# Masked attention in one core: pairs of heads written out, three PSUM banks in turn, and sums copied in another order

**Trace summary.** One profiled execution on the slowest core, in us unless ns is written; L12 is line 12 of the kernel. 1 busy time (PEld: TensorE's weight loads), 2 busy tenths in 40 slices (PEclk: granted clock), 3 DMA queues, 4 the chain that ended last, 5 costly groups with the idle time before them and its releaser, 6 DMA issues.

```text
span 3241.0 us, 49178 instructions
## 1 busy us (share of the span) xinstructions
PE 3107.0 (96%) x14500; PEld 2513.5 (78%) x14500; DVE 1992.7 (61%) x3574; ACT 1600.2 (49%) x3188; POOL 1288.9 (40%) x1004
## 2 busy tenths in 40 slices
PE   6999999999999789999999999999999999999998
PEld 4788888888888567777777777877777777777786
DVE  6212313411211388877878778878887887788875
ACT  4210212211111066666666666666666666666665
POOL 4000001100000156555555556556565555565654
PEclk9999999999999799999999999999999999999999
DMA  4545735634433634333433234324433443344330
GB/s 141 167 128 146 221 115 138 185 117 102 141 116 96 142 79 107 77 72 72 97 86 71 66 85 98 78 66 96 94 72 69 95 90 72 68 96 90 72 72 21
DMA packets 352207, 325.17 MB, mean 100 GB/s; under 512 B 276225, under 2 KB 276225, under 8 KB 339713
## 3 DMA queue, kind: packets, MB, share of 16 engines
q1 hardware_dynamic: 352000, 323.02, 40.4%
HBM read 205.52 MB, written 117.44 MB: 100 GB/s over the span
## 4 chain that ended last, share of the span: by engine, by line
PE 56%; DVE 6%; issue 3%; DMA 0%; ACT 0%; DVEq 0%; SPq 0%; ACTq 0%
PE rows L1207 11%; PE max L1142 8%; PE scores L1175 7%; PE acc L1193 7%; PE acc L1189 7%; PE acc L1191 7%; PE scores L1170 7%; DVE o_full L1111 2%; DVE part_max L1063 1%; PE scores L1173 1%; PE side L1152 1%; DVE inv L1090 1%; DVE inv L1097 1%; DVE p_low L860 0%; DVE wo_l L1081 0%
## 5 line engine op out<-in xcount | busy, mean ns | idle before, releaser
L860 POOL TENSOR_TENSOR p_low<-probs,p_high 128x512 fp32r<-128x512 f32 (+2 forms) x960 | 1216.0, 1278 | 884.8 <-ACT p_high L996 815.0
L992 ACT ACTIVATE probs<-scores 128x512 f32<-128x512 f32 (+3 forms) x1280 | 684.0, 534 | 633.0 <-PE scores L1175 620.8
L1063 DVE TENSOR_REDUCE part_max<-max 128x1 f32<-128x512 f32 (+3 forms) x1280 | 764.5, 601 | 206.9 <-PE max L1142 176.5
L996 ACT ACTIVATE p_high<-scores 128x512 fp32r<-128x512 f32 (+3 forms) x1280 | 680.3, 531 | 0.0
L1142 PE MATMUL max<-k,q 128*128 128x512 f32 (+3 forms) x1280 | 483.5, 379 | 84.7 <-DVE part_max L1063 66.7
L418 DVE TENSOR_TENSOR stage_l<-proj,stage_h 128x512 fp32r<-128x512 f32 x192 | 132.0, 689 | 692.4 <-ACT stage_h L410 651.9
L410 ACT ACTIVATE stage_h<-proj 128x512 fp32r<-128x512 f32 x192 | 114.5, 598 | 830.2 <-PE proj L341 435.4
L1175 PE MATMUL scores<-q,k 128*128 128x512 f32 (+3 forms) x1280 | 490.8, 383 | 0.0
L1170 PE MATMUL scores<-q,k 128*128 128x512 f32 (+3 forms) x1280 | 472.7, 369 | 0.3 <-ACT p_high L996 0.3
L1193 PE MATMUL acc<-p_low,v 128*128 128x512 f32 (+3 forms) x1280 | 469.2, 367 | 0.0
L1189 PE MATMUL acc<-p_high,v 128*128 128x512 f32 (+3 forms) x1280 | 467.3, 365 | 0.9 <-DVE p_low L860 0.6
(11 more groups left out here) (93 smaller groups left out, 4322.2 us busy)
## 6 DMA issues: line engine op xcount, KB each, us to landing
qk_h<-stage_h SPq DMA_DIRECT2D x128, 256.0 KB, 2.6
qk_l<-stage_l SPq DMA_DIRECT2D x128, 256.0 KB, 3.0
q<-qk_h SPq DMA_DIRECT2D x64, 512.0 KB, 4.9
k<-qk_h SPq DMA_DIRECT2D x64, 512.0 KB, 6.8
xs<-xT SPq DMA_DIRECT2D x40, 512.0 KB, 4.9
w_raw<-wqk SPq DMA_DIRECT2D x32, 512.0 KB, 4.0
v_h<-stage_h SPq DMA_DIRECT2D x64, 256.0 KB, 2.6
v_l<-stage_l SPq DMA_DIRECT2D x64, 256.0 KB, 3.1
```

The source lines that it names most:

```text
L860: eng.tensor_tensor(p_low[:, n % 4, part], probs[:, n % 4, part], p_high[:, n % 4, part].bitcast(F32), ALU.subtract).then_inc(done, 1)
L992: nc.scalar.activation(probs[:, n % 4, 0:cols], scores[n % 2][:, 0:cols], ACT.Exp, scale=SCALE).then_inc(exp_done, 1)
L996: nc.scalar.activation(p_high[:, n % 4, 0:cols], scores[n % 2][:, 0:cols], ACT.Exp, scale=SCALE).then_inc(high_act, 1)
L1063: nc.vector.tensor_reduce(part_max[:, s % 2, at, m:m + 1], max_bank[n % 2][:, 0:cols], AX.X, ALU.max).then_inc(max_read, 1)
```

**Timings so far.**

- time, median of 3 runs: 3242.12 us (3242.05 to 3242.49)
- the profiled execution: its own time: 3242.84 us
- the profiled execution: its span: 3241.0 us
- TensorE matmul busy: 3107.0 us, 96%
- VectorE busy: 1992.7 us, 61%
- ScalarE busy: 1600.2 us, 49%
- GpSimd busy: 1288.9 us, 40%
- mean granted TensorE clock: 0.987

**Task.**

```python
def _masked_attention(xf, Wq, Wk, Wv, lookahead):       # xf: [2, 2048, 1024]
    q = jnp.einsum('bnd,hed->bhne', xf, Wq)             # 8 heads of 64
    k = jnp.einsum('bnd,hed->bhne', xf, Wk)
    v = jnp.einsum('bnd,hed->bhne', xf, Wv)
    s = jnp.einsum('bhqe,bhke->bhqk', q, k) * scale
    mask = i[:, None] <= i[None, :] if lookahead else i[:, None] >= i[None, :]
    s = jnp.where(mask, s, jnp.finfo(s.dtype).min)
    return jnp.einsum('bhqk,bhke->bhqe', jax.nn.softmax(s), v)

o = jnp.concatenate([o_lb, o_la], axis=1).reshape(B, T * F, D)
out = jnp.einsum('bnd,od->bno', o, Wo).reshape(B, T, F, D)
# x is [2, 16, 128, 1024]; _gn normalizes 32 groups of channels
return x + attention(_gn(x), ...)
```

**Change tried.** It does three things in `attend`. All 16 pairs of heads are written out, so that all indices and counts are constants. The max units and the shift rows take three PSUM banks in turn, in the order in which they are computed; before, the max units took two in turn, and the shift rows had one of their own. And ScalarE's copy of the sums out of PSUM writes them in the order (a j r) of the division's output instead of (r j a), so that the division's two products read both of their inputs in order.

```diff
         scores = [bank(f"scores{n}") for n in range(2)]
-        max_bank = [bank(f"max{n}") for n in range(2)]
+        turning = [bank(f"turning{n}") for n in range(3)]
         acc = [bank(f"acc{n}") for n in range(2)]
-        side = bank("side")
...
         def pairs(eng, body):
 
-            body(0, LB, LB)
-            with eng.Fori(1, PAIRS // 2 - 1) as i:
-                body(i, LB, LB)
-            body(PAIRS // 2 - 1, LB, LA)
-            body(PAIRS // 2, LA, LA)
-            with eng.Fori(PAIRS // 2 + 1, PAIRS - 1) as i:
-                body(i, LA, LA)
-            body(PAIRS - 1, LA, None)
+            for i in range(PAIRS):
+                after = i + 1 - (i + 1 == PAIRS)
+                body(i, LB if i < PAIRS // 2 else LA,
+                     None if i + 1 == PAIRS else LB if after < PAIRS // 2 else LA)
...
+        places = {}
+
+        def take_place(step, kind, i, p, n):
+            if step in ("max", "shift"):
+                places[step, 2 * i + p, n] = len(places)
+
+        heads(None, take_place)
+        taken_by = list(places)
+
+        def turn_bank(step, i, p, n):
+            return turning[places[step, 2 * i + p, n] % 3]
+
+        def wait_turn(eng, step, i, p, n):
+
+            place = places[step, 2 * i + p, n]
+            if place >= 3:
+                before, head, unit = taken_by[place - 3]
+                if before == "max":
+                    eng.wait_ge(max_read, head * M_UNITS + unit + 1)
+                else:
+                    eng.wait_ge(shift_ready, head * STAGES + unit + 1)
...
-                    nc.scalar.activation(q2[E:E + 1, p, qb * NQ:(qb + 1) * NQ], side[E:E + 1, :],
+                    nc.scalar.activation(q2[E:E + 1, p, qb * NQ:(qb + 1) * NQ],
+                                         turn_bank("shift", i, p, n)[E:E + 1, :],
                                          ACT.Copy).then_inc(shift_ready, 1)
...
-                    nc.scalar.activation(acc_s[:, :], acc[n % 2][:, :], ACT.Copy).then_inc(acc_copied, 1)
+                    nc.scalar.activation(acc_s[:, :].rearrange("p (a j r) -> p a j r", a=2, j=JP),
+                                         acc[n % 2][:, :].rearrange("p (r j a) -> p a j r", j=JP, a=2),
+                                         ACT.Copy).then_inc(acc_copied, 1)
...
-                        sums, by = (x.rearrange("e (r j a) -> e a j r", j=JP, a=2)[:, a]
+                        sums, by = (x.rearrange("e (a j r) -> e a j r", j=JP, a=2)[:, a]
                                     for x in (acc_s[0:E, :], inv[:, :]))
...
-                    reached(pe, max_read, count(i, p, M_UNITS, n - 1))
-                    to = max_bank[n % 2]
+                    wait_turn(pe, "max", i, p, n)
+                    to = turn_bank("max", i, p, n)
...
-                    reached(pe, shift_ready, count(i, p, STAGES, n))
-                    nc.tensor.matmul(side[:, :], v[:, 0, 0, E:E + 1].broadcast_to([P, P]), diagonal[:, :, :],
+                    wait_turn(pe, "shift", i, p, n)
+                    nc.tensor.matmul(turn_bank("shift", i, p, n)[:, :], v[:, 0, 0, E:E + 1].broadcast_to([P, P]), diagonal[:, :, :],
                                      start=True, stop=True).then_inc(row_ready, 1)
```

More of the change, by code:

```diff
@@ L1052, in do @@
                     s, r, m, _, key, cols, square = max_unit(kind, n)
+                    bank_of = turn_bank("max", i, p, n)
                     dve.wait_ge(max_scored, count(i, p, M_UNITS, n + 1))
                     if square is not None:
-                        own = max_bank[n % 2][:, square - key:square - key + P]
+                        own = bank_of[:, square - key:square - key + P]
                         nc.vector.tensor_tensor(own, own, (beyond if kind == LB else below)[:, :].bitcast(F32),
@@ L1062, in do @@
                     at = r if kind == LB else 3 - r
-                    nc.vector.tensor_reduce(part_max[:, s % 2, at, m:m + 1], max_bank[n % 2][:, 0:cols],
+                    nc.vector.tensor_reduce(part_max[:, s % 2, at, m:m + 1], bank_of[:, 0:cols],
                                             AX.X, ALU.max).then_inc(max_read, 1)
```

**Estimate beforehand.** TensorE was taken to bound the attention stage, so only its idle or slow-clock time could be won. Loops 32 us plus third bank and shorter products 22 us: 3242 - 54 = 3188 us, likely between 3170 and 3212.

**Effect.** New time over old: 0.9849, so faster.

The changed kernel took 3198.01 us (3196.94 to 3199.52), the kernel before 3242.3 us in the same comparison: a ratio of 0.9849, 95% interval 0.9828 to 0.9871. By the two medians it is 44 us less, a ratio of 0.9863 and within the interval; one of the four executions of the kernel before took 3254.02 us. The forecast was 3188 us, range 3170 to 3212. The profiled execution took 3198.20 us, its span is 3196.4 us.

A forecast was written before the change was run, and what follows sets the result against it.

The forecast's parts named there:

- 32 us for writing the pairs out: Attention loops: writing twelve iterations out saves 6 x 3.8 + 6 x 1.6, about 32 us.
- 22 us for the third bank and the shorter products: Straight code's waits for VectorE to read a maximum: about two thirds of 34 us goes, 22 us.
- The place: Loop edges in attention: TensorE's longest wait for a maximum is 3.4 us there, 1.1 us in straight code.
- a loss of 3.8 us a pass in the first loop and 1.6 in the second: TensorE's matmuls in 130 us: 18.5 and 7.5 short of 627.5, so about 3.8 and 1.6 us lost an iteration.
- The way to the other side: Straight code, fetched once, never reused: 3.4 us stall in each of 32 heads, 109 us, 3297 us; slower: 0.06.
- two thirds of 34 us of waits: TensorE waits 4.3 us in two straight pairs, about 34 us over sixteen; about two thirds, 22 us, should go.
- the length of the products: VectorE's two division products: 943 ns each in strides, estimated 450 ns in order, a microsecond less each division.
- ScalarE's copy, which the forecast thought might become longer: ScalarE's copy of the sums, 602 ns, may take longer by the new order, but ScalarE has slack.

**Why the forecast's sum came out 10 us too large.**

The forecast added up two gains, 32 us for writing the pairs out and 22 us for the third bank and the shorter products, to 54 us; 44 came. The lengths of the pairs in the traces (a pair is two heads, taken from one shift matmul to the one eight later, over 15 pairs) give 32.7 and 10.8 us.

**The main cause is the loops' edges.** About 33 of the 44 us come from writing the pairs out. With that alone the kernel took 3214.1 us, 0.9897 of the time before (0.9868 to 0.9925), and every pair in its trace took 127.6 to 127.7 us, where the first loop's had taken about 132 and the second's about 130. The place was forecast rightly: after the branch back of a loop VectorE stood still for 2.65 us with nothing to wait for, and TensorE waited 3.4 us for it. That the forecast 32 us came so near is in part luck. The forecast read a loss of 3.8 us a pass in the first loop and 1.6 in the second from counts of matmuls in equal stretches, and took each six times; the traces show five edges in each loop, of 4.4 and 2.0 us, and the two slips offset each other.

VectorE was not alone. With the pairs written out for VectorE only, the kernel took 3229.05 us, and by the lengths of the pairs 16.1 of the 32.7 us were won. The rest is the other engines' edges; ScalarE's is seen, idle for 2.2 us after the scores that it needed had ended. How the rest divides was not tried.

Fetches of instructions stand at these edges in the traces, which record the DMA packets that carry instructions. Behind VectorE's branch back at 1668.54 us two such packets of 8 KB start at 1669.74 and 1669.87 us, and two more at 1672.35 and 1672.56; VectorE goes on at 1671.81 and 1674.15. Four packets come within 5 us of it at each of the ten edges. With VectorE's loops written out two remain (three at two of the edges), and the last pass of a loop, which does not branch back, has neither the four packets nor VectorE's idle time. The Trainium skill, "Runtime: NRT & Kernel Launch", section "Instruction fetch mechanics", says that a taken branch to a target outside the instructions held has to fetch them by DMA before the engine goes on; the trace agrees, with these packets and the 2.65 us.

**The way to the other side did not come.** It was feared that straight code would stall in every head, up to 109 us. In the changed kernel every one of the 15 pairs took 126.8 to 127.0 us, less than the 127.6 to 128.0 us of the pairs that were written out before.

**The mis-sized term is the second one, 22 us for the third bank and the shorter products; the traces show 10.8.** The forecast let the two take away two thirds of 34 us of waits, a share that it gave no working for. Two of its steps failed.

First, the length of the products. They were put at 450 ns, a microsecond less for each division; they take 768 ns on average, 0.35 us less for a division. Where a product runs undisturbed the order did what was forecast: 412 ns after and about 620 before. But 129 of the 256 begin while GpSimd is subtracting (it forms the low parts of the exponentials), by the trace, and those take 1.12 us on average: they end about 0.28 us after GpSimd's instruction does. With strides, in the kernel that was only written out, they ended 0.44 to 0.49 us after it. The mean of 943 ns was read as the cost of the strides, and what stood above 620 ns in it was time beside GpSimd: 122 of the 256 took 1.30 us. The Trainium skill, "SBUF — State Buffer", section "SBUF: two separate sides", has it that a VectorE operation with two SBUF inputs and a GpSimd operation that reads SBUF take the port pair that they share in turn, each for the whole instruction. The trace agrees in that every product of the changed kernel that begins during a subtraction ends behind it, with 1.12 us against 412 ns.

Second, the third bank. It was to share in the gain, and it won nothing. With pairs written out and three banks, but the old order, a pair took 127.7 us, as with two banks; with two banks and the new order it took 126.9 to 127.0 us, as with the whole change. With the pairs written out, the bank brought the wait for maxima from 47.8 to 1.1 us, and the same delay came up one step later, before the shift matmul (4.9 us with two banks, 42.2 with three). When in the changed kernel that matmul was put a slot later too, its wait fell from 30.0 to 10.4 us and the pair still took 126.9 to 127.0 us: the delay showed up at the next scores and at a bank, as far as the trace names it. VectorE has one long run of work around the last of a head's four divisions, and in these runs a further bank and a later slot only chose the step at which TensorE waits for its end.

What gave time was shorter work in that run. The two products of this last division took 1.07 and 1.59 us with strides (pairs written out) and 0.88 and 1.42 us in order, 0.36 us less, and 30 heads times 0.36 us is the 10.8 us; the other three divisions of a head became shorter too, and TensorE did not wait for them. With all 16 masks of a head narrowed to one column, each about 0.13 us shorter, a head gained only 0.12 us: the one mask behind the products counts. That the products end with GpSimd's run is read from the trace, and was not tried by itself. It is not GpSimd's time alone: its third subtraction became 0.20 us shorter with the products in order (1.68 to 1.48 us), and the rest of the 0.36 us is the shorter end behind it.

ScalarE's copy, which the forecast thought might become longer, did not: 602 ns before and after.

**What to carry to other kernels.**

Count an engine's instructions in equal stretches of looped and of written-out code before looking for anything finer: here that found the larger gain, 32 us where the pairs gave 32.7, though two slips offset each other in it; the length of each pair would have shown five edges and not six. If TensorE waits for another engine's unbroken run of work, ask whether a further buffer does more than move the wait to the next step that needs that engine: here it did not, and only shorter work in the run gave time. And before pricing a faster access pattern from the mean of a group, split the group by what else ran at the time: a mean of 943 ns here was one of about 620 and one of about 1,300.

**What the runs showed of the hardware.**

- A loop's edge left VectorE idle for 2.4 to 2.8 us, and in the first loop again for 2.0 to 2.3 us a few instructions on. In all, an edge cost a pair about 4.4 us in the first loop and 2.0 us in the second. Four DMA packets of instructions, 8 KB each, came within 5 us of VectorE's branch back at each edge.
- A product on VectorE that began while GpSimd was subtracting ended 0.27 to 0.28 us behind that subtraction with inputs in order, all 129 of them.
- VectorE's product of two 64x256 float32 inputs in SBUF took about 620 ns undisturbed with both read in steps of 16 elements, and 412 ns in order.
- ScalarE's copy of 128x512 out of PSUM took 602 ns in order and 602 ns with steps of 16 elements on the reading side.
- VectorE's addition to 128x1 in PSUM took 0.15 to 0.17 us, and to 128x128 0.28 to 0.30 us: about half of the longer time is there with a single column too.
